# Image 1's values copied whole by ScalarE, split on GpSimd

**Profiler page.** One profiled execution on the slowest core, in us unless ns is written; L12 is line 12 of the kernel. 1 busy time (PEld: TensorE's weight loads), 2 busy tenths in 40 slices (PEclk: granted clock), 3 DMA queues, 4 the chain that ended last, 5 costly groups with the idle time before them and its releaser, 6 DMA issues.

```text
span 167.1 us, 2601 instructions
## 1 busy us (share of the span) xinstructions
PE 161.3 (97%) x965; PEld 135.0 (81%) x965; DVE 128.6 (77%) x217; ACT 93.8 (56%) x178; POOL 68.2 (41%) x79
## 2 busy tenths in 40 slices
PE   7998999899999999999999999999999999999994
PEld 6875787687888887888788887888788888888893
DVE  1334797999888877788888887588889888888612
ACT  3034477678557546537566655447576666665710
POOL 1016685287102295262425287251525252830420
DMA  4602221000000010000000110000000101000111
GB/s 138 208 0 53 77 64 62 0 4 2 2 0 0 4 63 0 0 0 4 0 0 22 43 65 1 0 0 0 0 6 2 63 3 64 0 0 0 63 67 63
DMA packets 2829, 4.76 MB, mean 29 GB/s; under 512 B 448, under 2 KB 1280, under 8 KB 2816
## 3 DMA queue, kind: packets, MB, share of 16 engines
q1 hardware_dynamic: 2304, 4.39, 7.6%
q10 hardware_dynamic: 512, 0.20, 0.6%
HBM read 2.49 MB, written 2.10 MB: 27 GB/s over the span
## 4 chain that ended last, share of the span: by engine, by line
PE 87%; DVE 9%; ACT 2%; issue 1%; POOL 0%; ACTq 0%; DVEq 0%; POOLq 0%
PE numer L347 23%; PE turned L327 15%; PE ring L231 9%; PE ring L233 8%; PE ring L232 8%; PE aux L293 4%; DVE negmax L720 3%; PE aux L354 3%; PE aux L243 2%; PE aux L237 2%; DVE P L728 2%; PE aux L360 2%; PE ring L237 2%; PE aux L231 2%; PE aux L233 2%; PE aux L232 2%
## 5 line engine op out<-in xcount | busy, mean ns | idle before, releaser
L877 POOL TENSOR_SCALAR shift<-negmax,rho 128x1 f32<-128x1 f32 x32 | 26.8, 838 | 72.0 <-DVE negmax L720 69.9
L720 DVE TENSOR_REDUCE negmax<-ring 128x1 f32<-128x1024 f32 x32 | 39.1, 1223 | 14.5 <-PE ring L233 14.0
L552 ACT ACTIVATE PT_hi<-turned 128x512 fp32r<-128x512 f32 x62 | 33.6, 596 | 14.9 <-PE turned L327 14.8
L544 ACT ACTIVATE P<-ring,shift 128x1024 f32<-128x1024 f32 x32 | 35.8, 1118 | 10.9 <-POOL shift L877 10.7
L735 DVE TENSOR_TENSOR PT_lo<-turned,PT_hi 128x512 fp32r<-128x512 f32 x62 | 39.6, 680 | 0.6 <-ACT PT_hi L552 0.4
L327 PE MATMUL turned<-identity,P 128*128 128x128 f32 x256 | 33.4, 273 | 0.0
L327 PEld LDWEIGHTS turned<-identity,P 128*128 128x128 f32 x256 | 29.6, 141 | 3.1
L231 PE MATMUL ring<-Z_hi,t_hi 128*128 128x512 f32 x64 | 26.7, 417 | 0.4 <-ACT P L544 0.3
L728 DVE TENSOR_SCALAR P<-P,rden 128x1024 f32<-128x1024 f32 x32 | 25.4, 792 | 1.1
L233 PE MATMUL ring<-Z_lo,t_hi 128*128 128x512 f32 x64 | 25.2, 394 | 0.0
L232 PE MATMUL ring<-Z_hi,t_lo 128*128 128x512 f32 x64 | 25.2, 393 | 0.0
(11 more groups left out here) (119 smaller groups left out, 202.4 us busy)
## 6 DMA issues: line engine op xcount, KB each, us to landing
out_dram<-result SPq DMA_DIRECT2D x7, 256.0 KB, 2.0
X<-x_dram SPq DMA_DIRECT2D x3, 512.0 KB, 4.3
X<-x_dram SPq DMA_DIRECT2D x2, 256.0 KB, 3.9
out_dram<-result SPq DMA_DIRECT2D x1, 192.0 KB, 1.9
w<-weights_dram SPq DMA_DIRECT2D x1, 128.0 KB, 5.2
wi<-inner_dram ACTq DMA_DIRECT2D x1, 64.2 KB, 5.4
pg_w<-pg_weights_dram ACTq DMA_DIRECT2D x1, 64.0 KB, 3.4
pg_b<-pg_bias_dram ACTq DMA_DIRECT2D x1, 64.0 KB, 5.0
```

Source lines behind the costliest of these rows:

```text
L544: nc.scalar.activation(P[:, n % P_BUFFERS, :], ring[:, n % 2, :], ACT.Exp, bias=shift[:, t:t + 1], accum_out=den[:, t:t + 1]).then_inc(pro ...
L552: nc.scalar.activation(PT_hi[:, group % GROUPS, half_chunks(half), k * TILE:(k + 1) * TILE], turned[:, columns(half)].rearrange("p (j r) - ...
L720: nc.vector.tensor_reduce(negmax[:, t:t + 1], ring[:, n % 2, :], AX.X, ALU.max, negate=True).then_inc(max_ready, 1)
L877: nc.gpsimd.tensor_scalar(shift[:, t:t + 1], negmax[:, t:t + 1], rho[:, b % 2, t:t + 1], rho[:, b % 2, t:t + 1], ALU.subtract, ALU.add).th ...
```

**Starting point.**

- measured time: 169.17 us (169.02 to 169.28)
- span of the profiled execution: 167.1 us
- TensorE matmul busy: 161.3 us (97%)
- TensorE weight load busy: 135.0 us (81%)
- VectorE busy: 128.6 us (77%)
- ScalarE busy: 93.8 us (56%)
- GpSimd busy: 68.2 us (41%)
- chain that ended last: PE 87%, DVE 9%, ACT 2%, issue 1%

**Computes.**

```python
# block 1: linear attention, folded by the kernel into one 128x128 map per image
theta_x = conv1x1(x, theta_w, theta_b)^T      # 1024 x 64
phi_x, g_x = conv1x1(x, phi_w, phi_b), conv1x1(x, g_w, g_b)^T
z = x + conv1x1(((theta_x @ phi_x / N) @ g_x)^T, out_w, out_b)

# block 2: softmax attention over 1024 pixels, values are z itself
theta, phi = conv1x1(z, theta_w, theta_b), conv1x1(z, phi_w, phi_b)
scores = einsum('ncp,ncq->npq', theta, phi) / sqrt(128)
attn = softmax(scores, axis=-1)
out = z + conv1x1(einsum('npq,ncq->ncp', attn, z), conv1_w, conv1_b)
```

**Patch.** Image 1's three value jobs are handled another way. ScalarE writes `rho` (an activation with the bias `r0`) and copies the values to `V_plain` in place of `V_hi`, and gives the bank back itself. VectorE no longer writes `rho` and `V_lo` for this image. GpSimd makes `V_hi` and `V_lo` out of `V_plain`, one part each after the row shifts of iterations 5, 6 and 7. TensorE's first `attend` piece of image 1 waits for the three parts. Images 2 and 3 are as before.

```diff
-SPLIT_ORDER = [... if job in ("t0", "t1") or (b and job in ("A", "V0", "V1", "V2"))]
+SPLIT_ORDER = [... if job in ("t0", "t1") or (b and job == "A") or (b > 1 and job in ("V0", "V1", "V2"))]
@@ attend, g == 0
                             pe.wait_ge(first_v_lo, len(V_PARTS))
+                        elif b == 1:
+                            pe.wait_ge(second_v_lo, len(V_PARTS))
@@ ScalarE
+            def second_values(part):
+                act.wait_ge(first_v_lo, len(V_PARTS))
+                act.wait_ge(aux_ready, aux_after(1, f"V{part}"))
+                first, last = V_PARTS[part]
+                nc.scalar.activation(rho[:, 1, first:last].rearrange("p (j c) -> p j c", c=1),
+                                     chunks_of(aux, part)[:, :, C:C + 1], ACT.Identity, bias=r0)
+                nc.scalar.activation(V_plain[:, first * C:last * C].rearrange("p (j c) -> p j c", c=C),
+                                     chunks_of(aux, part)[:, :, 0:C], ACT.Copy).then_inc(aux_free, 1)
+
             def high_V(b, part):
+                if b == 1:
+                    second_values(part)
+                    return
@@ GpSimd
-            def split_first_values(part):
+            def split_values(b, part, copied, count, high, low):
                 first, last = V_PARTS[part]
                 cols = slice(first * C, last * C)
-                pool.wait_ge(first_v_copied, part + 1)
-                nc.gpsimd.tensor_copy(V_hi[:, 0, cols], V_plain[:, cols]).then_inc(first_v_hi, 1)
-                pool.wait_ge(first_v_hi, part + 1)
-                nc.gpsimd.tensor_tensor(V_lo[:, 0, cols], V_plain[:, cols], V_hi[:, 0, cols].bitcast(F32),
-                                        ALU.subtract).then_inc(first_v_lo, 1)
+                pool.wait_ge(copied, count)
+                nc.gpsimd.tensor_copy(V_hi[:, b, cols], V_plain[:, cols]).then_inc(high, 1)
+                pool.wait_ge(high, part + 1)
+                nc.gpsimd.tensor_tensor(V_lo[:, b, cols], V_plain[:, cols], V_hi[:, b, cols].bitcast(F32),
+                                        ALU.subtract).then_inc(low, 1)
+
+            def split_second_values(part):
+                split_values(1, part, aux_free, aux_after(1, f"V{part}"), second_v_hi, second_v_lo)
@@ GpSimd, loop over n (image i, tile t)
                     if n < len(V_PARTS):
                         split_first_values(n)
+                    if i == 0 and t >= TILES - len(V_PARTS):
+                        split_second_values(t - (TILES - len(V_PARTS)))
```

More of the change, by code:

```diff
@@ L59 @@
              + [(b, job) for b in range(2, IMAGES) for job in JOBS])
-SPLIT_ORDER = [(b, job) for b, job in AUX_ORDER if job in ("t0", "t1") or (b and job in ("A", "V0", "V1", "V2"))]
+SPLIT_ORDER = [(b, job) for b, job in AUX_ORDER if job in ("t0", "t1") or (b and job == "A") or (b > 1 and job in ("V0", "V1", "V2"))]
 def aux_before(b, job):
@@ L153, in build @@
         first_rho = sem("first_rho")
+        second_v_hi, second_v_lo = sem("second_v_hi"), sem("second_v_lo")
         scores_ready, max_ready, shift_ready = sem("scores_ready"), sem("max_ready"), sem("shift_ready")
@@ L894, in finish, with split_first_values @@
                                         ALU.add).then_inc(result_ready, 1)
-            def split_first_values(part):
+            def split_values(b, part, copied, count, high, low):
                 first, last = V_PARTS[part]
                 cols = slice(first * C, last * C)
-                pool.wait_ge(first_v_copied, part + 1)
-                nc.gpsimd.tensor_copy(V_hi[:, 0, cols], V_plain[:, cols]).then_inc(first_v_hi, 1)
-                pool.wait_ge(first_v_hi, part + 1)
-                nc.gpsimd.tensor_tensor(V_lo[:, 0, cols], V_plain[:, cols], V_hi[:, 0, cols].bitcast(F32),
-                                        ALU.subtract).then_inc(first_v_lo, 1)
+                pool.wait_ge(copied, count)
[3 more added lines that the diff above has]
+                                        ALU.subtract).then_inc(low, 1)
+            def split_first_values(part):
+                split_values(0, part, first_v_copied, part + 1, first_v_hi, first_v_lo)
+            def split_second_values(part):
+                split_values(1, part, aux_free, aux_after(1, f"V{part}"), second_v_hi, second_v_lo)
             row_shift(0)
```

**Estimate beforehand.** TensorE was taken to bound the kernel from 42 to 52 us, where the change acts. The one gain, 0.1 to 0.2 us at V1, gave 169.17 - 0.15, about 169.0 us, range 168.6 to 169.4 us.

**Effect.** About level: a run takes 0.17% less time than it did.

The kernel after takes 168.7 us, the median of 12 runs (168.43 to 169.02), beside 169.05 us for the kernel before, again 12 runs (168.75 to 169.28). The ratio is 0.9983, with a 95% interval of 0.9976 to 0.9990. That is 0.29 us less (0.17 to 0.41 us), or 0.17%: faster beyond the interval, and close to 0.2%, which the interval reaches past.

What follows compares the result with a forecast made beforehand.

Steps and rivals of the forecast that it cites:

- the term: At V1's weight load on TensorE: the earlier release of the bank gains 0.1 to 0.2 us.
- VectorE doesn't set TensorE's pace there: From 42 to 52 us TensorE bounds the kernel, so of the change only the bank's earlier release counts.
- the six: Operations taken off VectorE, about 2.1 us: three of 0.22 us and three of 0.41 to 0.55 us.
- Most of V1's wait is hidden: V1's weight load waits 0.35 us for V0's low part, mostly hidden because it may run behind the last score matmul.
- the bank was to be free 0.75 us after V0's end: After V0 ends near 42.55 us, ScalarE needs 0.2 us (row term) and 0.49 us (copy); bank free about 43.3 us.
- the end of the scores: TensorE's scores ahead of V1 end at 43.77 us, after the bank is free, so V1 loads its weights at once.
- V2 and t1 hardly waited for the bank: At the jobs after V1, TensorE hardly waited for the bank; no gain was counted there.
- ScalarE's room: Three small operations, 0.2 us each, go ahead of ScalarE's splits and exponentials; VectorE's freed time covers them.
- the feared way to the slower side: Exponentials of three tiles 0.2 us later each, bank hand-over unchanged: about 169.8 us; chance of slower by over 0.2%: 0.11.
- GpSimd was said to idle over 4 us before each of the shifts concerned: Three GpSimd splits of about 1.5 us fit in idle time over 4 us, each ending ahead of the next row maximum.

**Why the prediction was right.**

- **The forecast.** 169.0 us from a base of 169.17 us, a gain of 0.15 us, within 0.2%. Measured were 168.7 against 169.05 us, ratio 0.9983 (0.9976 to 0.9990), a gain of 0.29 us (0.17 to 0.41). The direction and the place were right. So was the class, but by little: 0.17% lies near the border, and the interval reaches 0.24%. The forecast gain lies below the interval: the term was taken as 0.1 to 0.2 us, the trace has 0.19 us, and the times have somewhat more. Another 0.12 us of the distance between 169.0 and 168.7 us is the base, 169.17 us over 3 runs and 169.05 us over 12.
- **The main cause.** The kernel gained because the bank came back sooner between two jobs. TensorE makes image 1's values in three jobs, V0, V1 and V2, that share one PSUM bank, and V1 waited for the bank that V0 had filled. Before, ScalarE copied the high part and then VectorE wrote the row term and the low part before it gave the bank back, 1.24 us after V0's end. After, ScalarE alone does this in 0.94 us, the weight load of V1 no longer waits 0.35 us, and from the last score matmul to the first transpose it is 0.90 us in place of 1.09 us. With V0 alone handled the new way those 0.19 us were there. With the bank held by a second copy they were gone, though VectorE stayed free: V1's weight load waited 0.44 us for that copy and V1 came 0.08 us later than before the change. That kernel took 169.35 us (ratio 1.0027, 1.0015 to 1.0039), of which over half was lost elsewhere. With V0 and V1 handled the new way the kernel took 168.69 us, a ratio of 0.9981 (0.9970 to 0.9993).
- **VectorE's freed time gained nothing that shows.** The prediction said that VectorE doesn't set TensorE's pace there. With two operations per job of the same length put back on VectorE, writing tiles that nobody reads, the distance was 0.89 us, so the gain stayed, and the kernel took 168.62 us (ratio 0.9986, 0.9972 to 1.0000). With V1 and V2 alone handled the new way, four of VectorE's six operations were gone and the distance was 1.08 us, as before; the kernel took 168.99 us (ratio 1.0011, 0.9997 to 1.0024). The prediction added the six up to 2.1 us; VectorE's busy time fell by 1.8 us, as neighbouring records overlap. The Trainium skill, page Perfetto Trace Analysis, section Optimizing Scalar/DVE Operations, says that work may be moved from a saturated VectorE to ScalarE or GpSimd. Here the move paid with VectorE busy for 77% of the span and TensorE for 97%: it shortened the hand-over of a buffer.
- **"Most of V1's wait is hidden" was mis-sized.** Part of the 0.35 us was hidden, but 0.19 us were not, so 0.16 us, a little less than half, were. That puts the gain at the upper end of the 0.1 to 0.2 us. After, the weight load of V1 starts at 43.37 us, together with the last score matmul and 0.23 us ahead of its own. The Trainium skill, page TensorE: Matmul & The Clock Gate, section Step-by-step: what each phase is for, says that weight loads are pulled ahead of running matmuls; the trace agrees, with these 0.23 us.
- **A term that was mis-sized:** the bank was to be free 0.75 us after V0's end, and it took 0.94 us. The row term took 0.26 us, and the copy began 0.35 us after the row term had begun, not 0.2 us. At V1 and V2 the copy began 0.16 us after the row term; why it took longer at V0 is open. The prediction held the return against the end of the scores, which it put at 43.77 us (the last score matmul's record ends at 43.54 + 0.39 = 43.93 us). The weight load now begins with the start of the last score matmul, so for all of the 0.19 us the bank had to be back by then. It was, but by little: it came back at 43.32 us, and the weight load started at 43.37 us.
- **A step that failed:** "V2 and t1 hardly waited for the bank". This holds for the kernel before, but not for one in which V1 comes earlier. With V0 alone handled the new way V2's weight load waited 0.26 us for VectorE, and 0.09 of the 0.19 us were given back; the ratio was 0.9999 (0.9985 to 1.0013). With V0 and V1 handled the new way it was not given back. The early return behind V1 is what keeps the gain; V2's is worth nothing. The prediction had no price for this, and it cost nothing only because the change brings the return behind V1 forward too.
- **ScalarE and GpSimd** had room, as forecast, but not for the reasons given. ScalarE's room was put down to VectorE's freed time. Its exponential between V1 and V2 moved 0.19 us later against the matmuls around it (46.30 us before, 46.13 us after, where the matmuls have moved by 0.36 us), the next two kept their places to 0.02 us, and no matmul waited for them. None did with VectorE's load put back either. So the feared way to the slower side, 0.2 us lost at each of three tiles, didn't come about. GpSimd was said to idle over 4 us before each of the shifts concerned. It was 4.13, 3.37 and 2.75 us; its splits left 2.40, 1.81 and 1.58 us, which was enough.
- **What stays open:** the three kernels that return the banks of V0 and V1 early measured 0.9981 to 0.9986, 0.24 to 0.32 us, where the trace has 0.19 us. All three intervals hold 0.9989, so this may be the spread of the runs alone. And in the kernel with the second copy, 0.27 us were lost at a late start of ScalarE at 124.55 us, 0.38 us after the matmuls it waited for in place of 0.10 us, in a part that the edit doesn't touch. With V1 and V2 alone handled the new way ScalarE started as late, 0.42 us in place of 0.10 us after V1's end, and no matmul waited for it. No run shows the cause of either.

**What to carry to other kernels.**

Where jobs pass one buffer along, count the time from the producer's end to the buffer's return, and cut the number of engines in that chain: here one hand-over less between engines gained 0.19 us, and 1.8 us of freed work gained nothing that shows. The gain ends where the next job's weights could load anyway, and a part of it is given back at the next hand-over unless that one is early too, so change neighbouring hand-overs together and look at each wait behind the first. A wait of a weight load is worth only what isn't hidden behind the matmul ahead: read the distance between matmuls, not the wait.

**What the runs showed of the hardware that was not expected.**

- A ScalarE activation of three columns out of PSUM took 0.26 us, and the copy of 384 columns behind it started 0.35 us after its start at V0 and 0.16 us at V1, with the same two instructions.
- The arrival of the first input moves the whole trace: in the six profiled executions besides that of the kernel before, the first products on it started between 6.81 and 7.48 us, a spread of 0.67 us, over twice the effect under study. A single span can't tell such kernels apart.
